# The first experts' tile loops written out, with constants in the waits

### What is the reference?

```python
vals, idx = jax.lax.top_k(xn @ Wg + bg, 2)
topk_w = jax.nn.softmax(vals, axis=-1)
...
def step(acc, params):
    W1a_e, b1a_e, W1b_e, b1b_e, W2_e, b2_e, w_e = params
    a = xf @ W1a_e + b1a_e
    b = xf @ W1b_e + b1b_e
    y = jax.nn.silu(a) * b @ W2_e + b2_e
    return (acc + w_e[:, None] * y, None)
```

### What was edited?

The loops of TensorE, VectorE and ScalarE over four tiles a turn are written out as Python loops over the 36 tiles. Every count in a wait and every index into the table of experts becomes a constant. The loads from the table stay, as do the register addresses of weights and biases. The loops of SyncE and GpSimd stay as they are.

```diff
         def up0(h, t, free):
-            e = pe.value_load(tile_e[0:1, bass.ds(t, 1)], min_val=0, max_val=E0 - 1)
+            e = pe.value_load(tile_e[0:1, t:t + 1], min_val=0, max_val=E0 - 1)
...
         def down0(h, t, free):
-            e = pe.value_load(tile_e[0:1, bass.ds(t, 1)], min_val=0, max_val=E0 - 1)
+            e = pe.value_load(tile_e[0:1, t:t + 1], min_val=0, max_val=E0 - 1)
...
-        with pe.Fori(0, PASSES) as i:
-            for u in range(4):
-                t, h = i * 4 + (PEEL + u), (PEEL + u) % 2
-                turn_x0((PEEL + u + 1) % XB, i + (1 + (PEEL + u + 1) // XB), i * 4 + (PEEL + u + 1))
-                up0(h, t, i * 4 + (PEEL + u - 1))
-                turn_g0(1 - h, i * 4 + (PEEL + u - 1), i * 4 + (PEEL + u - 1))
-                down0(h, i * 4 + (PEEL + u - 2), i * 4 + (PEEL + u - 1))
+        for t in range(PEEL, T0 - 1):
+            turn_x0((t + 1) % XB, (t + 1) // XB + 1, t + 1)
+            up0(t % 2, t, t - 1)
+            turn_g0((t - 1) % 2, t - 1, t - 1)
+            down0(t % 2, t - 2, t - 1)
...
-        with act.Fori(0, PASSES) as i:
-            for u in range(4):
-                h, b = (PEEL + u) % 2, (PEEL + u - 2) % XB
-                take_x0(1 - h, i * 4 + (PEEL + u + 1))
-                silu0(h, i * 4 + (PEEL + u))
-                take_g0(1 - h, i * 4 + (PEEL + u - 1))
-                take_y0(b, i if PEEL + u - 2 < XB else i + 1, i * 4 + (PEEL + u - 2))
+        for t in range(PEEL, T0 - 1):
+            take_x0((t + 1) % 2, t + 1)
+            silu0(t % 2, t)
+            take_g0((t - 1) % 2, t - 1)
+            take_y0((t - 2) % XB, (t - 2) // XB, t - 2)
...
         def gate0(h, b, uses, t, free):
-            e = dve.value_load(tile_e[0:1, bass.ds(t, 1)], min_val=0, max_val=E0 - 1)
+            e = dve.value_load(tile_e[0:1, t:t + 1], min_val=0, max_val=E0 - 1)
...
-        with dve.Fori(0, PASSES) as i:
-            for u in range(4):
-                gate0((PEEL + u) % 2, (PEEL + u) % XB, i if PEEL + u < XB else i + 1, i * 4 + (PEEL + u),
-                      i * 4 + (PEEL + u - 1))
+        for t in range(PEEL, T0 - 1):
+            gate0(t % 2, t % XB, t // XB, t, t - 1)
```

More of the change, by code:

```diff
@@ L87 @@
 PEEL = 2
-PASSES = (T0 - PEEL - 1) // 4
-assert T0 == PEEL + 4 * PASSES + 1
 E1, F1 = 16, 176
```

### Where does the old version spend its time?

One profiled execution on the slowest core, in us unless ns is written; L12 is line 12 of the kernel. 1 busy time (PEld: TensorE's weight loads), 2 busy tenths in 40 slices (PEclk: granted clock), 3 DMA queues, 4 the chain that ended last, 5 costly groups with the idle time before them and its releaser, 6 DMA issues.

```text
span 1200.4 us, 22734 instructions
## 1 busy us (share of the span) xinstructions
PE 1015.3 (85%) x8200; PEld 434.4 (36%) x8233; DVE 911.6 (76%) x1434; ACT 783.1 (65%) x1563; POOL 205.2 (17%) x207
## 2 busy tenths in 40 slices
PE   6599989999999999999999984559999384868990
PEld 3222222222222222222222224426666262735660
DVE  5899979999999999999999968525565588553334
ACT  2259979999999999999999982224444463431333
POOL 7210000000000000000000000722222240073662
PEclk9679989999999999999999996579999696978995
DMA  3498970000000000000000008511111210012423
GB/s 117 142 231 205 159 100 14 2 14 14 15 1 15 14 15 2 14 14 15 1 15 1 1 1 264 159 33 39 33 36 30 72 38 0 1 40 51 125 77 105
DMA packets 76833, 66.85 MB, mean 56 GB/s; under 512 B 9386, under 2 KB 66111, under 8 KB 76743
## 3 DMA queue, kind: packets, MB, share of 16 engines
q1 hardware_dynamic: 70647, 53.91, 18.6%
q0 software_dynamic: 6096, 11.71, 3.4%
HBM read 34.93 MB, written 33.04 MB: 57 GB/s over the span
## 4 chain that ended last, share of the span: by engine, by line
PE 61%; ACT 11%; DVE 11%; issue 8%; POOL 4%; DMA 3%; SPq 1%; DVEq 0%; POOLq 0%; ACTq 0%
PE PVp L745 20%; PE ST L734 18%; ACT E L1131 9%; PE SM L872 6%; POOL xslots L586 3%; PE SM L1045 3%; PE SM L692 2%; DVE mx L1450 2%; PE ST L1055 2%; PE ST L719 2%; PE PVp L889 1%; DVE U L1691 1%; DVE XS L1531 1%; PE ST L925 1%; PE ST L710 1%
## 5 line engine op out<-in xcount | busy, mean ns | idle before, releaser
L1450 DVE TENSOR_REDUCE mx<-SM 128x1 f32<-128x1024 f32 x512 | 592.2, 1218 | 45.8 <-PE SM L692 45.8
L1131 ACT ACTIVATE E<-ST 128x512 f32<-128x512 f32 x1024 | 552.9, 600 | 57.8 <-PE ST L734 46.0
L692 PE MATMUL SM<-KG,QG 64*128 64x512 bf16 x1024 | 333.0, 393 | 10.7 <-DMA KG<-krows 4.3
L734 PE MATMUL ST<-Q,KG 64*128 64x512 bf16 x1024 | 325.8, 386 | 6.0 <-ACT E L1131 5.2
L745 PE MATMUL PVp<-E,Vw 128*32 128x256 f32 x4096 | 322.8, 393 | 0.4 <-ACT E L1131 0.4
L586 POOL DMA_INDIRECT xslots<-XI,idx x64 | 63.5, 993 | 762.5 <-DVE idx L1603 743.8
L745 PEld LDWEIGHTS PVp<-E,Vw 128*32 128x32 f32 x4096 | 84.6, 108 | 190.8 <-ACT E L1131 173.7
L734 PEld LDWEIGHTS ST<-Q,KG 64*128 64x128 bf16 x1024 | 67.9, 93 | 233.7 <-ACT E L1131 197.4
L692 PEld LDWEIGHTS SM<-KG,QG 64*128 64x128 bf16 x1024 | 65.4, 94 | 43.0 <-DVE mx L1450 37.8
L1687 DVE TENSOR_TENSOR A<-SM,B 128x512 f32<-128x512 f32 x39 | 27.0, 692 | 70.9 <-PE SM L872 70.9
L1237 ACT ACTIVATE A<-A 128x512 f32<-128x512 f32 x39 | 24.6, 631 | 77.4 <-DVE A L1687 77.4
(11 more groups left out here) (311 smaller groups left out, 1056.1 us busy)
## 6 DMA issues: line engine op xcount, KB each, us to landing
xslots<-XS SPq DMA_DIRECT2D x4, 2064.0 KB, 34.6
xslots<-XS SPq DMA_DIRECT2D x1, 3096.0 KB, 13.2
QG<-qrows SPq DMA_DIRECT2D x64, 48.0 KB
KG<-krows SPq DMA_DIRECT2D x64, 48.0 KB
XE<-xslots SPq DMA_DIRECT2D x39, 64.5 KB, 1.8
VF<-xslots SPq DMA_DIRECT2D x16, 129.0 KB
orows<-XS POOLq DMA_DIRECT2D x4, 512.0 KB, 9.1
W1A<-in_W1a SPq DMA_DIRECT2D x8, 256.0 KB, 7.0
```

What stands on the lines that cost most here:

```text
L692: ins = pe.matmul(SM[n % 2][:, C * h:C * (h + 1)], QG[g % GB][r, P * qt:P * (qt + 1)], KG[g % GB][r, aa % 2, C * h:C * (h + 1)], start=Tru ...
L734: pe.matmul(bank[:], KG[g % GB][r, aa % 2, P * k:P * (k + 1)], Q2[p % 2][r, :], start=True, stop=True).then_inc(st_ready, 1)
L1131: act.activation(E[s % NE][:, aa, :], ST[n % 3][:], ACT.Exp).then_inc(st_taken, 1)
L1450: dve.reduce_max(mx[p % 2][:, m // 4, aa:aa + 1], SM[n % 2][:], AX).then_inc(sm_taken, 1)
```

### What were the times without the change?

| what | value |
|---|---|
| time, median of 3 runs (lowest to highest) | 1200.64 us (1200.2 to 1202.72) |
| the profiled execution's own time, its span | 1202.22 us, 1200.4 us |
| instructions of TensorE (PE, with weight loads) over the span | 8200 + 8233 |
| 800 to 860 us: PE, DVE, ACT, POOL busy | 55.77, 34.84, 26.05, 15.52 us |
| 860 to 928 us: PE, DVE, ACT, POOL busy | 64.16, 40.67, 30.56, 18.43 us |
| granted TensorE clock, 800 to 928 us | 1.00 |
| idle time of PE ahead of the first up matmul (L872), 800 to 928 us | 7.9 us |

### What happened to the run time?

Faster: a run takes 0.65% less time than it did.

The kernel after took 1193.97 us (median of 4 runs, 1192.37 to 1194.77), beside 1201.68 us for the kernel before (1200.2 to 1202.79); the ratio is 0.9935, with a 95% interval of 0.9917 to 0.9952. The spans of the two profiles differ by 1200.4 - 1192.9 = 7.5 us, and nearly all of it was gained in the changed stage. The start of tile 0's first up matmul moved from 794.14 to 793.83 us, that of tile 2 (the first of the former loop) from 801.46 to 800.76 us, that of tile 38 from 927.43 to 920.07 us. So tiles 2 to 38 took 119.31 us instead of 125.98 us, 6.67 us less.

A forecast was written before the change was run, and what follows sets the result against it. The prediction took TensorE to bound the stage, its sequencer being late in two of four tiles; 8.6 us from the larger surplus plus 2.2 us from the smaller made 10.8 us, giving 1189.8 us, range 1186 to 1196.5 us.

The forecast's parts named there:

- TensorE's sequencer is late: Gap before the first up matmul, 0.48 and 0.96 us in two of four tiles, read as branch, register arithmetic and table loads.
- the longer stream: Strongest way to slower: fetching three engines' longer instruction stream costs each of 36 tiles about 0.5 us; slower's chance 0.05.
- The feared +18 us of fetching: Instruction fetch over 36 tiles, set against 13 us gained: about 1205.6 us; chance of slower by over 0.2% 0.05.
- 10.8 us expected: Stage shortened by 8.6 us from the larger surplus plus 2.2 us from the smaller: about 1189.8 us in all.
- the larger surplus: 0.96 us in one of four tiles, between token transpose and first up matmul; expected to go, 8.6 us.
- the smaller one: 0.48 us in another of four tiles, at the same place; about half expected to go, 2.2 us.
- what remains: Table loads and register addressing of the weights stay, so some of the smaller surplus was taken as left.
- the 13.0 us: Most that nine turns lose to both surpluses before the first up matmul: 9 x (0.48 + 0.96) us.

### Why was the prediction right in direction and too large?

**The main cause.** The stage ran on a cycle over two tiles: bias add, silu and gating multiply (2.15 us), then TensorE's sequencer with two table loads, their register work, the waits and in every other cycle the branch, then the next up product but one up to its bias add (2.13 us). The change shortened the sequencer's stretch alone. Over the 18 cycles from tile 2 to tile 38 it averaged 2.92 us with a branch and 2.51 us without in the kernel before, and 2.34 us in the kernel after; the other two parts stayed at 2.15 and 2.13 us. That is 9 x 0.58 + 9 x 0.17 = 6.7 us, all of the fall of tiles 2 to 38 from 125.98 to 119.31 us. With TensorE's loop alone written out the tiles took 120.32 us; with the loops of VectorE and ScalarE alone written out, 126.36 us, and the kernel's time was 0.9998 of that before.

**Right: TensorE's sequencer is late, though the profile names a bias add of VectorE as releaser.** The chain of the profile after still names that add. But the add, silu and gating multiply took 2.15 us before and after, and the gap shrank with the sequencer's work. The Trainium skill (Perfetto Trace Analysis, Per-instruction lifecycle) states that of a sequencer-only instruction the profile holds the execution alone, and not its wait for a semaphore. The trace agrees: the row of the sequencer's own wait for ScalarE's copy shows 51 ns in each of its 38 executions, however long it stood.

**Right: VectorE and ScalarE don't share in the gain, and the longer stream costs no 0.5 us a tile.** The feared +18 us of fetching did not appear. The profile after has 66 + 34 instruction packets instead of 60 + 30, and with the down product's table load moved ahead of the wait, written-out tiles ran at 3.16 us each.

**Wrong: the size, 10.8 us expected, 7.5 us of span (7.7 us of the medians) measured.** In the kernel before, two of four tiles took 0.48 and 0.96 us more than TensorE's own 3.16 us. I had expected the larger surplus to go whole (8.6 us over nine turns) and half of the smaller one to go with it (2.2 us). The step that failed was the larger surplus: without the branch the tile behind it did not fall to 3.16 us. I had read the two surpluses as delays of single tiles, on top of an engine that was otherwise the bound. They were what the two-tile cycle had beyond 2 x 3.16 = 6.32 us, and without branch and arithmetic the cycle still had 6.63 us on average. So every second tile kept 0.31 us. From averages of 0.88 and 0.48 us over the nine turns, the larger surplus thus gave 5.2 us instead of 8.6 us, the smaller 1.5 us instead of 2.2 us. The half was a guess, and that it came out near is luck. The table loads, which I had named as what remains, did hold it: with one of the two loads moved ahead of the wait for the gating multiply, the tiles took 113.69 us, 3.16 us each, 12.3 us less than before. That is nearly the 13.0 us that I had set as the most the change could give, but it took a reordering besides writing the loop out. The same move with every loop kept brought them to 116.05 us, 9.9 us less.

**How the gain splits.** By the averages above, nine branches at 2.92 - 2.51 = 0.41 us make 3.7 us of the 6.7 us, and the register arithmetic of waits and indices the other 3.0 us. With TensorE's turn made 12 tiles long, six branches fewer gave 3.80 us, 0.63 us each. Nine would be 5.7 us, an estimate from that run, which would leave 1 us to the arithmetic. The two ways don't agree, in part because in that run the cycles without a branch became shorter too, by 0.06 us on average; why is open.

**What stays open.** With TensorE's loop alone written out the tiles took 1.0 us more than after the full change, and written-out loops on the other two engines alone took 0.4 us more than before; the two don't fit together as a cost of those loops. In all these traces VectorE's and ScalarE's part of the cycle is 2.15 us. The differences lie in the sequencer's stretch (2.40 us on average against 2.34 us, and 2.74 us against 2.72 us); why it took longer there was not isolated. Also open is what holds the sequencer behind a waiting transpose. The Trainium skill (Perfetto Trace Analysis, Sequencer Loop) has an engine instruction pushed into a queue, where it waits for its semaphores. By that alone the sequencer could run on to the table load. In this trace the load began 57 to 59 ns behind the gating multiply in 38 of 39 tiles, so it did not. Nor does that take four transposes in the queue: where the token transpose of tile 1 alone waited for its DMA, the table load behind it began 38 ns after the DMA's last semaphore update (at 792.87 us in the kernel after, at 793.18 us in the kernel before). No run varied further how much stood in the queue.

### What carries over to other kernels?

Before writing a loop out, look for the cycle that its tiles run on, over two tiles as well as one, and put the sequencer's loads and register work on it beside the engines' work. If such a load stands behind a wait that ends late, move it ahead of the wait: here, with the loops kept, that brought tiles 2 to 38 to 116.05 us, where writing the loops out brought 119.31 us. TensorE's busy time did not show this cycle: before the move it was 118.71 of 119.31 us with the loops written out, and 5.6 us could still be gained. A gap that changed its size with the tile's place in a turn belonged here to a cycle with little slack, not to one slow instruction.

### What did the runs show of the hardware?

- A load of one number from on-chip memory into a register of TensorE's sequencer took about 300 ns, and with the register work behind it about 0.65 us; the load behind the loop's branch took 422 ns in the turn that was read.
- The sequencer did not pass a transpose that waited for VectorE's gate: the table load behind it started 57 to 59 ns after the gate's end. Nothing that it reads held it back: in the kernel with the load placed earlier it began at 850.7 us, 1.2 us before the gate ended at 851.90 us. A single transpose that waited for a DMA held it as well, until 38 ns after the DMA's last semaphore update.
- A loop turn's end (counter, branch, register update) occupied TensorE's sequencer for about 0.5 us. Its effect on the time was 0.41 us, by the cycles with and without it in the kernel before, to 0.63 us for each of six branches left out.
